# Four small moves in a two-layer transformer kernel: head output, denominators, projected keys, probability buffers

**Profile.** How to read it: one execution, slowest core, us unless ns; L and a number is a source line. 1 busy time by engine, 2 the same in 40 slices (tenths; PEclk the granted TensorE clock), 3 DMA queues, 4 the chain that set the end, 5 groups by cost and what they waited for, 6 DMA issues and landing times.

```text
span 5052.4 us, 91711 instructions
## 1 busy us (share of the span) xinstructions
PE 4302.1 (85%) x25473; PEld 1846.2 (37%) x25473; DVE 3833.5 (76%) x6583; ACT 2691.3 (53%) x3650; POOL 1868.6 (37%) x2912
## 2 busy tenths in 40 slices
PE   2999998779789999787979999978797999996879
PEld 1222222456422222254642222225563222222556
DVE  6799997783489999596349999959545999995943
ACT  2377778222247777722234777762222677775222
POOL 0344444431134444443013444444202344444510
PEclk8699999889879999998987999999897899998989
DMA  2421210100241221010032221110005111111000
GB/s 89 138 46 46 45 45 21 36 0 11 71 118 46 46 47 44 12 34 0 17 120 68 45 46 46 46 41 0 0 25 163 31 46 46 45 33 39 0 1 17
DMA packets 136733, 223.57 MB, mean 44 GB/s; under 512 B 23696, under 2 KB 94240, under 8 KB 135760
## 3 DMA queue, kind: packets, MB, share of 16 engines
q1 hardware_dynamic: 136272, 218.00, 15.9%
HBM read 141.38 MB, written 75.50 MB: 43 GB/s over the span
## 4 chain that ended last, share of the span: by engine, by line
DVE 34%; PE 33%; issue 22%; POOL 5%; DVEq 2%; DMA 2%; ACT 2%; SPq 1%; POOLq 0%; ACTq 0%; PEldq 0%
DVE arena L726 21%; PE ps L772 8%; PE ps L1519 4%; PE ps L711 4%; PE ps L708 3%; PE ps L1499 2%; DVE arena L223 1%; POOL arena L574 1%; PE ps L1360 1%; DVE arena L214 1%; PE ps L1378 1%; DVE arena L224 1%; PE ps L1369 1%; PE ps L1523 1%; DVE arena L230 1%
## 5 line engine op out<-in xcount | busy, mean ns | idle before, releaser
L726 DVE TENSOR_REDUCE arena<-ps 128x1 f32<-128x512 f32 x4096 | 2545.5, 682 | 121.9 <-PE ps L711 89.9
L839 ACT ACTIVATE arena<-ps 128x1024 f32<-128x1024 f32 x2048 | 1987.0, 1023 | 443.5 <-PE ps L755 224.8
L772 PE MATMUL ps<-arena 128*32 128x512 f32 x8192 | 1096.3, 607 | 81.6 <-issue 50.0
L708 PE MATMUL ps<-arena 48*128 48x512 f16 (+3 forms) x2560 | 881.8, 363 | 64.7
L869 POOL TENSOR_TENSOR arena<-arena,mask 128x128 f32<-128x128 f32 x1024 | 466.4, 456 | 1168.8 <-ACT arena L839 1156.3
L711 PE MATMUL ps<-arena 48*128 48x512 f16 (+3 forms) x2304 | 815.9, 366 | 45.0 <-DVE arena L726 2.4
L755 PE MATMUL ps<-arena 49*128 49x512 f16 (+3 forms) x2304 | 538.2, 345 | 7.6 <-ACT arena L839 6.5
L711 PEld LDWEIGHTS ps<-arena 48*128 48x128 f16 x2304 | 217.1, 95 | 871.3 <-DVE arena L726 828.4
L759 PE MATMUL ps<-arena 49*128 49x512 f16 (+3 forms) x2560 | 528.8, 349 | 7.8 <-ACT arena L839 7.8
L871 POOL TENSOR_TENSOR arena<-arena 128x128 f32<-128x128 f32 x1024 | 464.4, 454 | 80.4
L708 PEld LDWEIGHTS ps<-arena 48*128 48x128 f16 x2560 | 226.7, 94 | 662.8 <-DVE arena L726 638.7
(11 more groups left out here) (175 smaller groups left out, 4847.3 us busy)
## 6 DMA issues: line engine op xcount, KB each, us to landing
arena<-qk_rows SPq DMA_DIRECT2D x512, 192.0 KB, 4.6
qk_rows<-arena SPq DMA_DIRECT2D x192, 256.0 KB, 4.1
nd_dram<-osb SPq DMA_DIRECT2D x256, 64.0 KB
arena<-nd_dram SPq DMA_DIRECT2D x32, 512.0 KB, 4.5
X<-in_L_attn_x SPq DMA_DIRECT2D x16, 512.0 KB, 4.0
arena<-in_decay SPq DMA_DIRECT2D x4, 2048.0 KB, 8.3
out_x<-arena SPq DMA_DIRECT2D x64, 128.0 KB, 1.7
arena<-arena SPq DMA_DIRECT2D x256, 4.0 KB, 1.7
```

Of the source, the lines that this page charges most:

```text
L708: last = nc.tensor.matmul(bank[:, 0:edge], rows_of(s[QF], c, slice(P * qb, P * (qb + 1))), rows_of(s[KR], c, slice(c * CH, c * CH + edge)) ...
L726: nc.vector.tensor_reduce(mx4[:, h % 2, qb, c:c + 1], ps[:, bank_of(*use), :], AX, ALU.max).then_inc(mx_read, 1)
L772: last = nc.tensor.matmul(ps[32 * c:32 * c + 32, 7, :], vst[h % SETS][:, kb, :], prob[kb % 2][:, c * CH:(c + 1) * CH], start=(kb == 0), st ...
L839: nc.scalar.activation(prob[kb % 2][:, half * 2 * CH:(half + 1) * 2 * CH], ps[:, 2 * half:2 * half + 2, :].rearrange("p a n -> p (a n)"), ...
```

**Starting point.**

| | before |
|---|---|
| time, median of 3 runs | 5055.02 us (5052.32 to 5056.29) |
| profiled execution: time, span | 5054.19 us, 5052.4 us |
| PE (TensorE matmul) busy | 4302.1 us, 85% |
| DVE (VectorE) busy | 3833.5 us, 76% |
| ACT (ScalarE) busy | 2691.3 us, 53% |
| POOL (GpSimd) busy | 1868.6 us, 37% |
| DMA queue, share of 16 engines | 15.9% |
| mean granted TensorE clock | 0.926 of full speed |

**Task.**

```python
# layer 0, attention of one batch; xn = layernorm(x)
q = xn @ Wq;  k = xn @ Wk;  v = xn @ Wv
latent = (k + v) @ W_down_kv
k, v = latent @ W_up_k, latent @ W_up_v
s = clip(einsum('hqd,hkd->hqk', heads(q), heads(k)) * scale, -1e4, 1e4)
s = s * exp(-1e-4 * abs(i_q - i_k))            # decay with distance
out = softmax(s, -1) @ heads(v)
x1 = x + out @ Wo + ffn_fp4(xn)                # blockwise FP4, gated, 704 hidden
# layer 1: another attention without an N x N product, and a 1024-wide ffn
x2 = x1 + linear_attention(layernorm(x1)) + ffn_bitlinear(layernorm(x1))
```

**Patch.** Four parts. (1) ScalarE copies the output of head h-1 after the second exponential of key block 0 of head h, where it came after the first exponential of key block 1. (2) The last head uses four probability buffers, and its value products lag two key blocks instead of one. (3) Denominators are loaded as 128 rows of 256, inverted in one instruction, stored, and loaded back with each row repeated for the 16 features of its head; before, they were loaded repeated 16 times and inverted in four pieces of 128x1024. (4) Four of the 16 query/key pieces (the keys of heads 8 to 15) are projected between the maxima of head 0. Of the parts of queries and keys, two are stored where three were (one stood there twice); loading a head takes 16 transfers where it took 8, and heads 1 and 2 are loaded after all pieces are stored.

```diff
-        qk_rows = nc.dram_tensor("qk_rows", (2, 2, PARTS, D, S), fp16, kind="Internal").ap()
+        qk_rows = nc.dram_tensor("qk_rows", (2, 2, 2, D, S), fp16, kind="Internal").ap()
+        inv_dram = nc.dram_tensor("inv_dram", (H, S), fp32, kind="Internal").ap()
...
+        LATER = HALF + 4
+        AFTER = {2 * j + 1: LATER + j for j in range(len(QK) - LATER)}
...  proj_tensor
-            for i in range(HALF, len(QK)):
+            for i in range(HALF, LATER):
                 queries_or_keys(i)
                 values_of(i - HALF)
             pe.wait_ge(opnd_loaded[0], (set_uses(b, 0) + 1) * LOADS_A_HEAD)
             for qb in range(NT):
                 for c in range(NC):
                     maxima_tensor(pe, b, 0, qb, c)
+                if qb in AFTER:
+                    queries_or_keys(AFTER[qb])
+                    values_of(AFTER[qb] - HALF)
...  proj_vector
-            for i in range(HALF, len(QK)):
+            for i in range(HALF, LATER):
                 decayed(i)
             for qb in range(NT):
                 maxima_vector(v, b, 0, qb)
+                if qb in AFTER:
+                    decayed(AFTER[qb])
...  store_parts
-                sp.dma_start(qk_rows[kind, sg, both:both + 2, rows, cols].rearrange("a p n -> p a n"),
+                sp.dma_start(qk_rows[kind, sg, :, rows, cols].rearrange("a p n -> p a n"),
                              part[:, i % PB, sg]).then_inc(part_stored[i % PB], 16)
-            sp.dma_start(qk_rows[kind, :, again, rows, cols].rearrange("s p n -> p s n"),
-                         part[:, i % PB, :, 0, :]).then_inc(part_stored[i % PB], 16)
...  proj_sync
                 store_parts(sp, b, i)
-                if i % 4 == 3:
-                    load_head(sp, b, (i - HALF) // 4 + 1)
+            for h in range(1, SETS):
+                load_head(sp, b, h)
...  load_head
+                    of = qk_rows[kind, sg, :, h * DH:(h + 1) * DH, :]
+                    twice = (of.rearrange("a p n -> p a n"), of[0][:, None, :].to_broadcast([DH, 2, S]))[kind]
                     for base in (0, TILE):
-                        sp.dma_start(sets[j][tiles[sg]][base:base + ROWS, :], rows).then_inc(opnd_loaded[j], 16)
+                        sp.dma_start(sets[j][tiles[sg]][base:base + 2 * DH, :], twice).then_inc(opnd_loaded[j], 16)
+                        sp.dma_start(sets[j][tiles[sg]][base + 2 * DH:base + ROWS, :], of[kind]).then_inc(opnd_loaded[j], 16)
...  heads_tensor
+            def last_step(h, kb):
+                if kb % 4 == 0:
+                    diagonal(h, kb)
+                scores(h, kb, 0)
+                if kb >= 2:
+                    values(h, kb - 2)
+                scores(h, kb, 1)
...
-            for h in range(H):
+            for h in range(H - 1):
                 for kb in range(NT):
                     step(h, kb)
+            step(H - 1, 0)
+            for kb in range(1, NT):
+                last_step(H - 1, kb)
+            values(H - 1, NT - 2)
             values(H - 1, NT - 1)
...  heads_scalar
-                        if half == 0:
+                        if half == 0 and (h < H - 1 or kb < 2):
                             a.wait_ge(pv_done, n * NT + (kb + 1))
-                        nc.scalar.activation(prob[kb % 2][:, half * 2 * CH:(half + 1) * 2 * CH],
+                        elif half == 0 and kb >= 4:
+                            a.wait_ge(pv_done, n * NT + (kb - 1))
+                        nc.scalar.activation(prob_of(h, kb)[:, half * 2 * CH:(half + 1) * 2 * CH],
...
-                        if h and kb == 1 and half == 0:
+                        if h and kb == 0 and half == 1:
                             out(h - 1)
...  heads_sync, after the last store of a head output
             sp.wait_ge(o_stored, (b + 1) * (H * OST) + OST)
+            load_den(sp, den_loaded)
...
+        def ratio_vector(v, b):
+            v.wait_ge(den_loaded, b * 16 + 16)
+            nc.vector.reciprocal(inv1, den1).then_inc(recip_done, 1)
+
         def ratio_sync(sp, b):
+            sp.wait_ge(recip_done, b + 1)
+            sp.dma_start(inv_dram.rearrange("h (a n) -> (h a) n", n=2 * P), inv1).then_inc(inv_stored, 16)
+            sp.wait_ge(inv_stored, b * 16 + 16)
             for c in range(NC):
                 cols = slice(c * CH, (c + 1) * CH)
-                for i, part_of in ((1, den), (0, attnT)):
-                    sp.dma_start(part_of[:, :, cols], nd_dram[i, :, cols].rearrange("(k p) n -> p k n", p=P))\
-                        .then_inc(nd_loaded, 16)
-                sp.wait_ge(nd_loaded, (b * NC + c + 1) * 32)
-
-        def ratio_vector(v, b, c):
-            cols = bass.ds(c * CH, CH)
-            v.wait_ge(nd_loaded, (b * NC + c + 1) * 32)
-            nc.vector.reciprocal(den[:, :, cols], den[:, :, cols]).then_inc(recip_done, 1)
+                for k in range(KT):
+                    inv = inv_dram[k * (H // KT):(k + 1) * (H // KT), cols]
+                    sp.dma_start(den[:, k, cols], inv[:, None, :].to_broadcast([H // KT, DH, CH])).then_inc(nd_loaded, 16)
+                sp.dma_start(attnT[:, :, cols], nd_dram[0, :, cols].rearrange("(k p) n -> p k n", p=P)).then_inc(nd_loaded, 16)
+                sp.wait_ge(nd_loaded, (b * NC + c + 1) * RATIO_LOADS)
...  ffn0_vector
+            ratio_vector(v, b)
             front(0, 0)
             front(1, 1)
-            ratio_vector(v, b, 0)
             front(2, 0)
             back(0, 0)
             settle(v)
             with v.Fori(0, NT // 4 - 1) as i:
-                ratio_vector(v, b, i + 1)
                 for u in range(1, 5):
                     step(i * 4 + u, u % 2)
```

More of the change, by code:

```diff
@@ L32 @@
 RING = 3
-PARTS = 3
 def maxima_at(h, kb):
@@ L486, in program @@
         f_ready, high_ready, low_vector, low_pool = (sem(n) for n in ("f_ready", "high_ready", "low_vector", "low_pool"))
-        PARTS_STORED = 3 * 16
+        PARTS_STORED = 2 * 16
         part_stored = [sem(f"part_stored{i}") for i in range(PB)]
@@ L619, in store_parts @@
             rows, cols = slice(m * P, (m + 1) * P), slice(c * CH, (c + 1) * CH)
-            both, again = ((1, 0), (0, 2))[kind]
             for sg in range(2):
@@ L660, in program, with prob_of @@
         pdiag = [carve(CH) for _ in range(2)]
+        spare = arena[:, 2 * S:4 * S]
+        last_prob = prob + [spare[:, 0:S], spare[:, S:2 * S]]
+        def prob_of(h, kb):
+            return last_prob[kb % 4] if h == H - 1 else prob[kb % 2]
         vst = [carve(NT * 32).rearrange("p (t n) -> p t n", t=NT) for _ in range(SETS)]
@@ L673, in program @@
         nd_loaded, recip_done = sem("nd_loaded"), sem("recip_done")
+        den_loaded, inv_stored = sem("den_loaded"), sem("inv_stored")
+        den1, inv1 = fmore[:, 0:2 * P], fmore[:, 2 * P:4 * P]
         OST = 16 * NC
         QF, QR, KF, KR = range(4)
-        LOADS_A_HEAD = 8 * 16
+        LOADS_A_HEAD = 16 * 16
         M_LOADS = 4 * 16
@@ L772, in values @@
                     last = nc.tensor.matmul(ps[32 * c:32 * c + 32, 7, :], vst[h % SETS][:, kb, :],
-                                            prob[kb % 2][:, c * CH:(c + 1) * CH], start=(kb == 0), stop=(kb == NT - 1))
+                                            prob_of(h, kb)[:, c * CH:(c + 1) * CH], start=(kb == 0), stop=(kb == NT - 1))
                 last.then_inc(pv_done, 1)
@@ L867, in heads_pool @@
                     g.wait_ge(prob_ready, n * (2 * NT) + (2 * kb + (kb * P) // (2 * CH) + 3))
-                    blk = prob[kb % 2][:, kb * P:(kb + 1) * P]
+                    blk = prob_of(h, kb)[:, kb * P:(kb + 1) * P]
                     nc.gpsimd.tensor_tensor(blk, blk, mask[:, 0, :], ALU.mult).then_inc(masked, 1)
@@ L883, in load_head @@
                 for sg in range(2):
-                    rows = qk_rows[kind, sg, :, h * DH:(h + 1) * DH, :].rearrange("a p n -> p a n")
+                    of = qk_rows[kind, sg, :, h * DH:(h + 1) * DH, :]
+                    twice = (of.rearrange("a p n -> p a n"), of[0][:, None, :].to_broadcast([DH, 2, S]))[kind]
                     for base in (0, TILE):
-                        sp.dma_start(sets[j][tiles[sg]][base:base + ROWS, :], rows).then_inc(opnd_loaded[j], 16)
+                        sp.dma_start(sets[j][tiles[sg]][base:base + 2 * DH, :], twice).then_inc(opnd_loaded[j], 16)
+                        sp.dma_start(sets[j][tiles[sg]][base + 2 * DH:base + ROWS, :], of[kind]).then_inc(opnd_loaded[j], 16)
         def store_m(sp, b, h):
@@ L909, in heads_sync, with load_den @@
             sp.wait_ge(o_stored, (b + 1) * (H * OST) + OST)
+            load_den(sp, den_loaded)
+        def load_den(sp, landed):
+            rows = nd_dram[1].rearrange("(h d) (a n) -> h d a n", d=DH, n=2 * P)[:, 0]
+            sp.dma_start(den1, rows).then_inc(landed, 16)
         vd_max, vd_turned, vd_done = sem("vd_max"), sem("vd_turned"), sem("vd_done")
@@ L963, in program @@
             "vector_ch", "prob_ready", "turned", "turned_copied", "out_ready", "out_copied", "out_stored"))
```

(23 more changed lines are left out.)

**Forecast.** The prediction took different engines to bound different stages, VectorE's maxima pacing the heads. Gains of 50 + 48 + 6 + 12 = 116 us gave 4939 us, between 4890 and 4990, with chance 0.93 of being over 0.2% faster.

**Outcome.** New time over old: 0.9687, so faster.

The kernel after takes 4895.55 us (median of 4 runs, 4893.90 to 4898.08); the kernel before, run beside it, 5054.01 us. The ratio is 0.9687, 95% interval 0.9672 to 0.9701: 158.5 us or 3.1% faster. The predicted time was 4939 us, with a range of 4890 to 4990.

What follows compares the result with a forecast made beforehand.

Steps and rivals of the forecast that it cites:

- All four terms: Gains forecast for the head boundaries 50 us, the denominators 48 us, the last head 6 us, head 0's maxima 12 us.
- The denominators: Feed-forward loop: TensorE also full, so 5 us of each 6.5 us reciprocal counts; 60 us saved, net 48 us.
- The other half of the term: After the last head's stores: loading denominators there delays the feed-forward start by about 3 us a batch.
- The head boundary: Copying head output one exponential earlier starts TensorE's value product sooner: 0.85 us at each of 60 boundaries, 50 us.
- The last head: Four buffers there gain 1.5 us a batch, 6 us, since ScalarE is already busy 18.8 of 20 us.
- Keys between the maxima: Head 0: TensorE and VectorE nearly full, so moving half the keys mostly displaces work; 3 us a batch, 12 us.
- The strongest way to be slower: Sixteen head 0 loads issued singly delay its maxima 30 us a batch; TensorE takes the feed-forward gain; slower chance 0.04.
- The 5080 us forecast: Total time forecast if head 0's loads kept its maxima waiting and the feed-forward gain went to TensorE.

**Why the prediction was right, and where its terms were too small.**

The change was forecast 116 us faster (4939 us) and is 158.5 us faster (4895.55 us, ratio 0.9687 with an interval of 0.9672 to 0.9701). The places and mechanisms were the right ones, except that one term let TensorE hide work that it did not hide. All four terms came out larger than forecast, so their errors added up. The time lies only 5.6 us above the lower end of the range (4890 to 4990); that the range still held is partly luck.

**The main cause is VectorE's time in the two stages that it paces**: in ffn0, where it inverted 128x1024 denominators for 6.55 us at a time, and at each head boundary, where it stood idle 1.04 us for a copy that came one exponential too late. Most of the gain comes from there: with only the denominators inverted as 128 rows of 256 the kernel takes 4978.08 us, 75.9 us less; with only the copy of the head output moved ahead by one exponential it takes 4992.14 us, 61.8 us less. Everything else together, without these two, takes 5020.57 us, 33.6 us less. The three sum to 12.8 us more than the whole, mostly because of stretches whose granted clock differs from run to run: 7.0 of the 75.9 us lie behind ffn0, where nothing was edited.

**The denominators: 48 us forecast, 75.9 us measured, 68.1 of it in the edited stretches.** The step that was wrong: TensorE is 99% busy in that loop too, so only 5 of each reciprocal's 6.5 us count. The trace of before shows 17.06 us for a loop step with a reciprocal; after, the same step takes 10.55 us. So 6.51 of 6.55 us were on the path, and 6.5 us again at the next loop turn; the third of a batch lies ahead of the first addition, where 5.0 us went, with the new reciprocal counted in. That is 18.0 us a batch, where 15 were forecast. Inverting weights for nobody at the same three places in the kernel after brought 78.6 us back by the medians and 72.4 us between the profiled executions: it is the time on VectorE that counts, not the waiting for denominators. TensorE's 99% was the busy share of one window between two reciprocals, with 83 matmuls in 20 us; in the window that holds the reciprocal there were 55, and after the change the steady pace needs 77 to 79, so TensorE was catching up in the full window and had room to do it. The Trainium skill, page "Trainium Kernel Development and Optimization", section "Performance Expectations", says that matmul busy time is a bad metric for how near a kernel is to its limit, because matmuls are pipelined; this trace agrees: in the window with matmuls busy 19.77 of 20 us, weight loads were busy only 13.29, and a loop step of that stage gave back 6.51 of the 6.55 us that VectorE was spared. The other half of the term was set too high: ffn0 was to begin 3 us later for the added load of the denominators. Its first normalisation comes 1.0 us later in each batch, 0.63 to 0.65 us of it the queue issuing that load.

**The head boundary: 50 us forecast, 61.8 us measured alone.** The mechanism was right: the copy holds the PSUM bank of the value product, TensorE stands before it in order, and the maxima behind it do not start. The size was 0.85 us a boundary, taken from TensorE's idle time with a deduction; the trace gives 58.0 us over the 56 boundaries from head 1 to head 15, 1.04 us each, which is the length of one exponential (1.02 us) and the 1.04 us that VectorE idled in the trace of before. VectorE's idle time before the maxima fell from 121.9 to 62.1 us with the copy alone. Moved the other way, one exponential later, the copy cost 120.8 us, about 2 us a boundary: 1 us by order and 1 us by a lower clock, told below.

**The last head: 6 us forecast, 14.0 us with its four buffers and without the two large parts, 10.4 us in the kernel after.** The forecast read "ScalarE is already busy 18.8 of 20 us" from one window, as though it held for the whole head; over 32 us of the head ScalarE was busy 28.5 us before and is busy 31.9 us with four buffers. In the kernel after, two of the four batches lost 3.6 us to a lower granted clock (0.95 and 0.89 in 32 us, 1.00 in the others).

**Keys between the maxima: 12 us forecast, 15.5 us measured.** "The work is mostly displaced" was right: ahead of head 0's maxima 58.3 us went, and 42.8 us came back among them. The strongest way to be slower, that sixteen head loads issued one by one would keep head 0 waiting, was real but small: the chain of waits now runs through those issues, which take 9.8 us where eight took 5.1, but the maxima still begin 14.7 us sooner after the first decayed piece in the first batch (36.8 us in place of 51.5). What the added loads cost, and what the fewer stored bytes gave, was not measured apart. The 5080 us forecast for that slower end does not follow from its own terms: 30 us a batch added, the feed-forward's gain lost and the other terms kept make about 5110 us.

**What to carry to other kernels.**

Before discounting a saved instruction because a second engine looks full, compare the period of steps that hold the instruction with steps that do not: here 17.06 against 10.34 us said what the busy share hid. When one engine copies a result out of a PSUM bank that the next product needs, place the copy at the first point where its input is done; here one exponential of 1.02 us ahead of it cost 1.04 us at every boundary, since the engine that paced the stage stood behind that product. Read the share of an engine over a whole stage before calling it saturated: here one 20 us window of ScalarE at 94% belonged to 32 us at 89%, and the 99% of TensorE to a loop whose next 20 us had it at 74%.

**What the runs showed of the hardware.**

A short idle stretch of TensorE can cost more than itself. In the kernel before, TensorE idled 0.96 us ahead of the value product at the first boundary, and the granted clock stayed at 1.00 (2.4 GHz) through the heads. With the copy one exponential later the idle stretch was 1.87 us, and at 54 of the 60 boundaries the granted clock fell to 0.50 (1.2 GHz) between 0.8 us before and 1.6 us after the value product began. Where it fell ahead of the product, its eight matmuls took 1.94 in place of 1.07 us, and VectorE idled 3.02 in place of 1.94 us. At the first boundary the same 1.87 us brought no lower clock. What decides between the two was not tested.

A reciprocal of 128x1024 took 6553 ns and one of 128x256 took 1752 ns: with a quarter of the columns 27% of the time. The queue took about 0.6 us to issue each load of a head's rows, whether of 192 KB (eight in 5.1 us, in the kernel before) or of 128 and 64 KB (sixteen in 9.8 us, after), so the number of transfers, not their bytes, set how long a head's loads took to issue.
